# Dot products in eight parts among layer 1 and half lookups, all transposes among the lookups, in a recommendation tower on one core

## The edit

- The transposes of both sub-tiles now stand among the lookups, one group ahead of each of the lookups 3 to 10 (before: those of sub-tile 0 ahead of lookups 7 to 10, those of sub-tile 1 ahead of each half of the first dot products).
- The dot products run in eight parts of 32 matmuls. Behind each of the first four stands one block of layer 1, behind each of the last four half a lookup of the next tile (in tile 0 a quarter lookup behind each of the eight). Lookups 0 and 1 of every tile are thus done ahead of its loop.
- Layer 2 follows lookups 3 and 4 instead of 1 and 2.
- VectorE's `output` stands after one-hot unit 23 and `split_z` after unit 35, instead of both after the last one.
- The ids of the one-hot tables are loaded in two halves, each as soon as its part of the buffer is free.
- GpSimd's loop of gathers is unrolled, reads the ids directly, and each group of gathers waits for its own transposes. ScalarE's copies of ids are gone.

```diff
-ALONE = NO - len(GROUPS)
+ALONE = NO - GT
-LAYER2_AFTER = (1, 2)
+LAYER2_AFTER = (3, 4)
+EARLY = 2
+IDS_HALF = 5
+OUTPUT_AT, SPLIT_Z_AT = 24, 36
...
             def tile(t, first, last):
                 if not (first or last):
-                    sp.wait_ge(onehots_made, t * UNITS + UNITS)
-                    load_ids_oh(t + 1)
+                    for half, b in enumerate((IDS_HALF, NO)):
+                        sp.wait_ge(onehots_made, t * UNITS + PER_TABLE * b)
+                        load_ids_oh(t + 1, half)
...
-            for s in range(SUBS):
-                gathers(s, ids_sb)
-            with pool.Fori(1, TILES) as t:
+            for t in range(TILES):
                 for s in range(SUBS):
-
-                    pool.wait_ge(ids_taken, t * SUBS - (SUBS - 1 - s))
-
-                    pool.sem_inc(gathers_begun, 1)
-                    gathers(s, ids_now)
+                    for g, (a, b) in enumerate(GROUPS):
+                        if t > 0:
+                            pool.wait_ge(transposed, (t - 1) * GT + s * len(GROUPS) + g + 1)
+                        for k in range(a, b):
+                            pool.indirect_dma_start(rows[:, s, k, :], None, tables[GATHERED[k]],
+                                                    bass.IndirectOffsetOnAxis(ap=ids_sb[:, t * SUBS + s, k:k + 1], axis=0)
+                                                    ).then_inc(rows_landed[s][g], 16)
...
-            def first_dot_products(t, first, with_layer1, first_mlp):
-
-
-                for half in range(2):
-                    transposes(t, 1, 2 * half, first)
-                    transposes(t, 1, 2 * half + 1, first)
-                    dot_products(t, 0, [2 * half, 2 * half + 1], first)
-                    if with_layer1:
-                        layer1(t - 1, half, first_mlp)
+            def dot_products_and(t, first, between):
+
+
+                for part in range(SUBS * PARTS):
+                    dot_products(t, part // PARTS, [part % PARTS], first)
+                    between(part)
...
+            def between_first(part):
+                lookup(1, part // PARTS, False, part % PARTS * UNIT, (part % PARTS + 1) * UNIT)
+
+            dot_products_and(0, True, between_first)
 
             def tile(t, early, last):
-                for k in range(2 if early else 0, NO):
+                for k in range(EARLY, NO):
                     if k >= ALONE:
-                        transposes(t, 0, k - ALONE, False)
+                        transposes(t, (k - ALONE) // len(GROUPS), (k - ALONE) % len(GROUPS), False)
                     lookup(t, k, False)
                     if k in LAYER2_AFTER and not early:
                         layer2(t - 2, LAYER2_AFTER.index(k))
-                first_dot_products(t, False, not last, early)
-                for part in range(PARTS):
-                    dot_products(t, 1, [part], False)
-                    if part % 2 == 1 and not last:
-                        layer1(t - 1, 2 + part // 2, early)
+
+                def between(part):
+                    if not last and part < N1:
+                        layer1(t - 1, part, early)
+                    if not last and part >= N1:
+                        c0 = part % 2 * (KC // 2)
+                        lookup(t + 1, (part - N1) // 2, False, c0, c0 + KC // 2)
+
+                dot_products_and(t, False, between)
...
-                onehots(t, range(RING, UNITS), False)
+                onehots(t, range(RING, PER_TABLE * IDS_HALF), False)
+                dve.wait_ge(ids_half_landed[1], t * 16)
+                onehots(t, range(PER_TABLE * IDS_HALF, OUTPUT_AT), False)
                 if not early:
                     output(t - 2)
+                onehots(t, range(OUTPUT_AT, SPLIT_Z_AT), False)
                 split_z(t - 1, early)
+                onehots(t, range(SPLIT_Z_AT, UNITS), False)
                 if not last:
                     first_onehots(t + 1)
```

More of the change, by code:

```diff
@@ L119, in tower @@
         ids_sb = sb("ids_sb", [P, BATCH // P, NG], I32)
-        ids_now = sb("ids_now", [P, SUBS, NG], I32)
         rowid = sb("rowid", [P, KC])
@@ L166, in tower @@
         ids_oh_landed = sem("ids_oh_landed")
+        ids_half_landed = [sem(f"ids_half_landed{n}") for n in range(2)]
         dense_landed = sem("dense_landed")
@@ L170, in tower @@
         consts_made = sem("consts_made")
-        ids_taken = sem("ids_taken")
         table_highs = sem("table_highs")
-        gathers_begun = sem("gathers_begun")
         ident_zeroed = sem("ident_zeroed")
@@ L242, in load_dense, with load_ids_oh @@
                              ).then_inc(dense_landed, 16)
[L244 to L247, removed]
+            def load_ids_oh(t, half):
+                a, b = ((0, IDS_HALF), (IDS_HALF, NO))[half]
+                sp.dma_start(ids_oh[:, a:b, :].rearrange("p n b -> p (n b)"),
+                             ids_flat[bass.ds(t, 1), a * TILE:b * TILE].rearrange("o n -> (o n)")
+                             .partition_broadcast(P)).then_inc(ids_half_landed[half], 16)
             def collect_pairs(t, first, last):
@@ L279, in _ @@
                 if n == NO + 2:
-                    sp.wait_ge(onehots_made, UNITS)
-                    load_ids_oh(1)
+                    for half, b in enumerate((IDS_HALF, NO)):
+                        sp.wait_ge(onehots_made, PER_TABLE * b)
+                        load_ids_oh(1, half)
                 stage(n)
@@ L307, in _ @@
             pool.wait_ge(ids_landed, 16)
[L309 to L313, removed]
-            for s in range(SUBS):
-                gathers(s, ids_sb)
-            with pool.Fori(1, TILES) as t:
-                for s in range(SUBS):
-                    pool.wait_ge(ids_taken, t * SUBS - (SUBS - 1 - s))
-                    pool.sem_inc(gathers_begun, 1)
-                    gathers(s, ids_now)
+            for t in range(TILES):
+                for s in range(SUBS):
+                    for g, (a, b) in enumerate(GROUPS):
[5 more added lines that the diff above has]
+                                                    ).then_inc(rows_landed[s][g], 16)
             pool.wait_ge(z_split, (TILES - 1) * ZC)
@@ L343, in transposes, with lookup @@
                 mm.then_inc(transposed, 1)
-            def lookup(t, k, first):
-                if first:
+            def lookup(t, k, first, c0=0, c1=KC):
+                if first and c0 == 0:
                     pe.wait_ge(raw_split, k + 1)
-                if not (first and k < 2):
+                if not (first and k < 2) and c0 == 0:
                     pe.wait_ge(lookups_saved, t * NO + max(k - 1, 0))
-                for c in range(KC):
+                for c in range(c0, c1):
                     unit, at = PER_TABLE * k + c // UNIT, c % UNIT
@@ L455, in _ @@
                 if k >= ALONE:
-                    transposes(0, 0, k - ALONE, True)
+                    transposes(0, (k - ALONE) // len(GROUPS), (k - ALONE) % len(GROUPS), True)
                 lookup(0, k, True)
             pe.wait_ge(ct_zeroed, 1)
-            first_dot_products(0, True, False, False)
-            for part in range(PARTS):
-                dot_products(0, 1, [part], True)
-                if part % 2 == 1:
-                    lookup(1, part // 2, False)
+            def between_first(part):
+                lookup(1, part // PARTS, False, part % PARTS * UNIT, (part % PARTS + 1) * UNIT)
+            dot_products_and(0, True, between_first)
             def tile(t, early, last):
-                for k in range(2 if early else 0, NO):
+                for k in range(EARLY, NO):
                     if k >= ALONE:
-                        transposes(t, 0, k - ALONE, False)
+                        transposes(t, (k - ALONE) // len(GROUPS), (k - ALONE) % len(GROUPS), False)
                     lookup(t, k, False)
@@ L513, in save_transposes @@
                                ACT.Copy).then_inc(transposes_saved, 1)
[L515 to L521, removed]
             def save_lookup(t, k):
@@ L557, in save_h1 @@
                                    bias=b1_sb[:, n:n + 1]).then_inc(h1_saved, 1)
[L559 to L564, removed]
             for k in range(NO):
@@ L571, in _ @@
                 if k >= ALONE:
-                    save_transposes(0, 0, k - ALONE)
+                    save_transposes(0, (k - ALONE) // len(GROUPS), (k - ALONE) % len(GROUPS))
                 if k + 2 < NO:
@@ L575, in _ @@
                 save_lookup(0, k)
[L576 to L581, removed]
+            for s in range(SUBS):
+                for bank in range(BANKS_G):
+                    save_gram(0, s, bank, True)
+            for k in range(EARLY):
+                save_lookup(1, k)
             def tile(t, first_mlp, last):
-                for k in range(NO):
+                for k in range(EARLY, NO):
                     if k == ALONE:
@@ L588, in tile @@
                     if k >= ALONE:
-                        save_transposes(t, 0, k - ALONE)
```

(16 more changed lines are left out.)

## What the kernel has to compute

```python
e = jnp.stack([tbl_0[ids[:, 0]], ..., tbl_25[ids[:, 25]]], axis=1)
combined = jnp.concatenate([dense_features[:, None, :], e], axis=1)      # 2048 x 27 x 128
interactions = jnp.einsum('bfd,bgd->bfg', combined, combined)
iu, ju = jnp.triu_indices(27, k=1)
z = jnp.concatenate([dense_features, interactions[:, iu, ju]], axis=1)
h = jnp.concatenate([z, dense_features], axis=1)
h = jnp.maximum(h @ W_top1 + b_top1, 0.0)        # 607 x 512
h = jnp.maximum(h @ W_top2 + b_top2, 0.0)        # 512 x 256
y = h @ W_top3                                   # 256 x 1
```

## The kernel as it stood

| what | value |
| --- | --- |
| time, median of 3 runs | 379.2 us (378.04 to 379.88) |
| profiled execution: its own time, and its span | 380.08 us, 378.2 us |
| busy in the span | PE 331.2, PE weight load 316.1, DVE 291.3, ACT 153.8, POOL 240.5 us |
| chain of waits, by engine | PE 80%, DVE 8%, issue 5%, DMA 5%, ACT 1% |
| chain of waits, by line | lookups L357 40%, layers L388 18%, dot products L377 14%, transposes L342 7% |
| PE waiting for issue, from 100 to 340 us | before L377 4.1 us in 5 waits, before L388 1.0 us in 1 |
| ScalarE's save of a lookup (L525), mean | 697 ns |
| granted TensorE clock, mean of the span | 0.977 |

### Profiler output for the unedited kernel

One profiled execution on the slowest core, in us unless ns is written; L12 is line 12 of the kernel. 1 busy time (PEld: TensorE's weight loads), 2 busy tenths in 40 slices (PEclk: granted clock), 3 DMA queues, 4 the chain that ended last, 5 costly groups with the idle time before them and its releaser, 6 DMA issues.

```text
span 378.2 us, 14938 instructions
## 1 busy us (share of the span) xinstructions
PE 331.2 (88%) x6321; PEld 316.1 (84%) x6321; DVE 291.3 (77%) x517; ACT 153.8 (41%) x251; POOL 240.5 (64%) x251
## 2 busy tenths in 40 slices
PE   0666677999899978999999999999999999994885
PEld 0656666998799967999899989998999989994884
DVE  4999869997389963999499976998499939970154
ACT  2343741455333533245434553255325542453101
POOL 6778647777777377772777577776777577730110
PEclk9999996999999999999999999999999999997699
DMA  6866672633262323622162315332352317210310
GB/s 201 223 202 170 196 227 66 207 91 129 57 226 69 111 52 118 174 56 95 51 221 74 118 49 203 92 91 73 137 153 55 117 50 234 62 36 5 148 33 1
DMA packets 27956, 44.18 MB, mean 117 GB/s; under 512 B 17054, under 2 KB 18876, under 8 KB 27925
## 3 DMA queue, kind: packets, MB, share of 16 engines
q1 hardware_dynamic: 20117, 27.88, 23.0%
q0 software_dynamic: 7808, 15.84, 15.8%
HBM read 33.21 MB, written 10.49 MB: 116 GB/s over the span
## 4 chain that ended last, share of the span: by engine, by line
PE 80%; DVE 8%; issue 5%; DMA 5%; ACT 1%; SPq 0%; DVEq 0%; ACTq 0%
PE ps_o L357 40%; PE ps_m L388 18%; PE ps_g L377 14%; PE ps_t L342 7%; DVE onehot L644 4%; DMA shared<-in_tbl 3%; DVE tab_lo L623 3%; DMA ids_oh<-in_ids_flat 1%; ACT tab_hi L504 1%; PE ps_o L427 1%; PE ps_t L427 0%; DVE h_lo L619 0%; SPq L238 0%; DVE h L631 0%; DVE h L633 0%
## 5 line engine op out<-in xcount | busy, mean ns | idle before, releaser
L311 POOL DMA_INDIRECT rows<-in_tbl,ids_now x210 | 203.8, 970 | 86.3 <-issue 62.2
L644 DVE TENSOR_TENSOR onehot<-ids_oh,rowid 128x512 fp32r<-128x512 uint16 x352 | 220.5, 699 | 8.9 <-DMA ids_oh<-in_ids_flat 8.6
L357 PE MATMUL ps_o<-onehot,tab_hi 125*128 125x256 f32 x704 | 176.7, 290 | 22.6 <-DVE tab_lo L623 22.6
L357 PE MATMUL ps_o<-onehot,tab_lo 125*128 125x256 f32 x704 | 172.8, 285 | 0.0
L357 PEld LDWEIGHTS ps_o<-onehot,tab_hi 125*128 125x128 f32 x704 | 135.9, 193 | 24.8 <-DVE tab_lo L623 12.9
L357 PEld LDWEIGHTS ps_o<-onehot,tab_lo 125*128 125x128 f32 x704 | 136.1, 193 | 0.0
L525 ACT ACTIVATE ct<-ps_o 128x256 f32<-128x256 f32 x88 | 61.3, 697 | 104.0 <-PE ps_o L357 104.0
L377 PE MATMUL ps_g<-ct 128*32 128x27 f32 x4096 | 55.2, 199 | 17.5 <-issue 15.2
L377 PEld LDWEIGHTS ps_g<-ct 128*32 128x32 f32 x4096 | 46.3, 113 | 27.4 <-issue 23.4
L540 ACT ACTIVATE gram<-ps_g 128x432 f32<-128x432 f32 x32 | 30.3, 947 | 60.7 <-PE ps_g L377 59.6
L511 ACT ACTIVATE ct<-ps_t 128x512 f32<-128x512 f32 x64 | 42.1, 688 | 4.9 <-PE ps_t L342 4.9
(11 more groups left out here) (68 smaller groups left out, 266.5 us busy)
## 6 DMA issues: line engine op xcount, KB each, us to landing
scratch<-gram SPq DMA_DIRECT2D x8, 864.0 KB, 3.8
shared<-in_tbl SPq DMA_DIRECT2D x11, 448.0 KB
ids_oh<-in_ids_flat SPq DMA_DIRECT2D x7, 704.0 KB
rows<-in_tbl,ids_now POOLq DMA_INDIRECT x210
scratch<-gram SPq DMA_DIRECT2D x8, 416.0 KB, 4.7
shared<-scratch SPq DMA_DIRECT2D x85, 27.0 KB
d_in<-in_dense SPq DMA_DIRECT2D x8, 128.0 KB
shared<-in_w SPq DMA_DIRECT2D x4, 256.0 KB
```

Source lines behind the costliest of these rows:

```text
L311: pool.indirect_dma_start(rows[:, s, k, :], None, tables[n], bass.IndirectOffsetOnAxis(ap=ids[:, s, k:k + 1], axis=0)).then_inc(rows_lande ...
L357: mm = pe.matmul(ps_o[:, k % 2, 0:TILE], tab[0:KR, k, c, :], onehot[0:KR, unit % RING, at, :], start=(c == 0 and part == 0), stop=(c == KC ...
L644: dve.tensor_tensor(onehot[:, unit % RING, :, :], ids_oh[:, k, :].unsqueeze(1).broadcast_to(shape), rowid[:, c:c + UNIT].unsqueeze(2).broa ...
```

## A guess before measuring

The prediction took the kernel before to be bound by TensorE from tile 2 on. It added 2.0 us in each of six tiles and took off 4 us at the start: 379.2 + 12 - 4 = 387 us, range 377 to 393.

## Measured

Run time went up by 12.1%.

The changed kernel takes 425.45 us (median of 4 runs, 422.3 to 427.29), against 379.28 us before (378.04 to 379.88). The ratio is 1.1213, 95% interval 1.1138 to 1.1289: slower by 46 us. The profiled execution has a span of 425.5 us and a mean granted clock of 0.952 (before: 378.2 us, 0.977).

The account below looks back on a forecast made before the run.

Parts of the forecast that it names:

- the change adds two waits, both of TensorE's, and nothing else: Per steady tile: TensorE waits 0.7 us for ScalarE's save and 2.1 us for one-hots; less 0.8 us of gaps, + 2.0 us.
- VectorE's output asks for layer 2 too early, so that TensorE then waits 2.1 us for one-hots: After lookup 4, tiles 2 to 7: VectorE has 15.5 us left, TensorE 13.9 us, so TensorE stalls 2.1 us per tile.
- The dot products wait 0.7 us for ScalarE's save of the last lookup: Ahead of the dot products: no transposes now cover ScalarE's save after the last lookup, + 0.7 us per tile.
- Nothing else waits in a tile: Tiles 2 to 7: beyond the 2.1 and 0.7 us waits no other was counted; + 2.0 us per tile, + 12 us.
- Shorter runs of dot products save 0.8 us of issue gaps in each of six tiles: Steady tiles: only 32 dot-product matmuls in a row, so issue gaps go, - 0.8 us per tile (5.1 us in 240 us).
- The start gains 4 us: Tiles 0 and 1: fewer issue gaps and transposes moved under the table loads save 3 us, tile 1 another 1 us.

## Looking back

### Why the prediction was wrong

The prediction was 387 us (range 377 to 393), slower than before; it came to 425.45 us, ratio 1.1213. The direction was right, the size was not. The step that failed is that the change adds two waits, both of TensorE's, and nothing else: GpSimd's gathers stand nowhere in the sum and were put at nothing. The runs showed two causes of the 46 us. They are told apart by the changed kernel with one edit, the last part of VectorE's split of z (into a high and a low part) done over 128 partitions instead of 95: (1.1213 - 1.0701) x 379.3 = 19 us go with it, and 0.0701 x 379.3 = 27 us stay. The second cause alone gives 406 us, which also lies outside the range.

**The cause that the prediction did not have, about 19 us: VectorE shuts out GpSimd's gathers.** In the kernel before the gathers were off the path: 30 per tile at 0.94 us and 0.30 us between them is 37.5 us, less than a tile. But the change puts the split of z in front of up to 19 one-hots that VectorE issues without a gap. In each of six tiles the gather that starts there is held until the stream ends, 9.4 to 12.5 us instead of 0.94 us. GpSimd then needs about 48 us per tile, more than any other engine, and in two tiles TensorE stands still for nearly 10 us. With the split of z widened to 128 partitions, and nothing else changed, all long gathers are gone and the kernel takes 1.070 times the time before instead of 1.121. One pause of VectorE two one-hots behind the split does the same (1.066). In the kernel before VectorE paused for ids behind the split of z, 0.15 to 1.95 us in tiles 1 to 6, and in five of these six tiles GpSimd was waiting itself when the one-hots began. The pause seems to be enough: with the gathers unrolled and earlier in the kernel before, GpSimd no longer waited there, VectorE still paused for 0.13 us or more, and no gather behind the split of z took over 1.43 us. The change took the pause away: behind the split now stand eight one-hots whose ids are there, and the ids of the next eleven land earlier, as they are loaded in two halves.

TensorE's wait also cost clock. It stood still from 281.9 to 291.5 us of the changed kernel, and the granted clock was 0.50 (1.2 GHz) from 287 to 295 us. Over 280 to 325 us its mean is 0.89, where the stretches on either side have 1.00. The chain of waits of the changed kernel there:

```profile
279.17 9.39 POOL rows L319
...
288.86 2.50 DMA rows<-in_tbl,ids_sb
...
291.48 0.90 PE ps_t L340 x3
292.37 3.35 PE ps_o L355 x16
```

A lookup takes 3.35 us there instead of 1.92 us.

The Trainium skill, in the page "SBUF — State Buffer", section "Who interferes with whom", says that a VectorE instruction with two inputs in SBUF contends with a GpSimd instruction that reads SBUF, and in the section "SBUF: two separate sides" that whichever of the two starts first has the shared port pair for its whole instruction, while the other is blocked. Both kinds are here: a one-hot reads ids and row numbers, a gather reads its ids. The traces agree in that one waits for the other, but not that the hold is one instruction long: a gather was held over up to 19 one-hots, and with the split over 128 partitions not even for one (0.96 us).

**The cause that it had, sized too small, about 27 us: the order of the work.** Here a tile's time is from the first dot-product matmul of the tile before to its own, and the steps of the prediction stand in italics:

- *VectorE's output asks for layer 2 too early, so that TensorE then waits 2.1 us for one-hots.* Right. VectorE idled 2.1 and 2.8 us per tile for layer 2. With the split of z widened and the output eight one-hot units later a tile took 43.1 us, with the split widened alone 45.3 us.
- *The dot products wait 0.7 us for ScalarE's save of the last lookup.* Right: TensorE stands still for 0.85 us.
- *Nothing else waits in a tile.* This step failed here too. Lookup 2 needs the PSUM bank that lookup 0 used, and ScalarE saves lookup 0 only after the last block of dot products, because the save overwrites what they still read. TensorE stands still for 0.5 to 0.7 us ahead of lookup 2, and lookup 2 then takes 2.18 us instead of 1.92 us; all in all it costs about 1.2 us per tile. By so much a tile was shorter with layer 2 moved in front of lookup 2, where both waits are gone (41.9 us), than with the output moved alone (43.1 us).
- *Shorter runs of dot products save 0.8 us of issue gaps in each of six tiles.* The total was about right, the place was not, and so it was luck that it fitted. The 5.1 us of gaps of the kernel before all lie in tiles 2 and 3 (43.0 and 43.9 us); from 150 to 338 us it has none over 0.15 us, and its tiles take 40.5 to 41.1 us. With the widened split no such gap is left in tiles 2 and 3: these two are 4.5 us longer than before together, and the four tiles behind them 4.5 us longer each, 22.5 us in all where the sum had 12 us.
- *The start gains 4 us.* This step failed too: it loses 4 us. The first dot products began at 50.8 us instead of 50.3 (51.1 with the widened split), and from there to the next tile's the kernel with the widened split took 41.6 us, the kernel before 38.4 us. TensorE's issue gaps in this stretch fell only from 4.9 to 2.3 us, and new waits came: 1.4 us for one-hots and 2.9 us for ScalarE's saves. Its busy time rose from 33.2 to 35.1 us; there the quarter lookups among the dot products took 0.7 to 1.3 us each, where a quarter of 1.92 us is 0.48 us. Why they are so slow wasn't tried alone.

The gathers' new program, the unrolled one, is innocent: alone in the kernel before it made no difference (ratio 0.9975, interval 0.9941 to 1.0009).

### What to carry to other kernels

When a change lets one engine's work run without gaps, or lets another engine start earlier, look at what one may take from the other; busy shares below 100% on either say nothing about it. Where indirect DMAs from GpSimd run beside a long stream of VectorE instructions that read two SBUF operands, look for single slices of many times the usual length, and try a wait of VectorE for its own result in the stream; here it cut the hold from 11.8 to 1.56 us. Widening the narrow instructions right ahead of the stream to 128 partitions took the hold away altogether. When an instruction that waits for another engine is moved into the middle of a stream, compute for each engine what is left to do after that wait ends; and for each buffer that is reused check where in its reader's program the release stands.

### What the runs showed of the hardware

- A stream of `TENSOR_TENSOR` instructions with both inputs in SBUF and no gap between them can shut a GpSimd indirect DMA out until it ends: 9.4 to 12.5 us where 0.94 us is usual (5.17 us in a stream of eight), and the gather always ended 0.82 us after the last of them. It happened in 6 tiles of 6 behind the split of z, a `CAST` and a `TENSOR_TENSOR` over 95 partitions, in all seven tiles with 97, and in none with 128, with the gather at the same point of the same stream.
- Narrow instructions at the head are neither needed nor enough: it also happened once (6.02 us) to a late gather in a stream without them, and a gather at the head of 11 one-hots right behind a split over 95 partitions of the weights took 1.02 us.
- One wait of VectorE for its own result was enough to let the gather through (1.56 us). Where VectorE paused for 0.13 us or more between the narrow instructions and the stream, no gather was held.
- VectorE ran a little faster while the gather was shut out: 19 one-hots in 11.52 us, against 11.88 us with gathers served beside them.

Which part of the chip keeps the hold from one VectorE instruction to the next, and why the width of the split of z decided here, stays open.
